# A second buffer for x, two row slots for the adjacency masks, and a new order of all engines in a four-layer graph kernel

### What does this kernel compute?

```python
h = jnp.maximum(_layernorm(x), 0.0)                      # norm0
deg = adj.sum(-1, keepdims=True)
agg = einsum('bij,bjf->bif', adj, h) / maximum(deg, EPS)
x = x + relu(einsum('bnf,of->bno', concatenate([h, agg], 2), W))

h = jnp.maximum(_layernorm(x), 0.0)                      # norm1
H = (adj != 0)                                           # Dn from H and adj[0], Be from H
# out = Dn * H (Be * H^T (h W^T)) + b, twice, 256 -> 512 -> 256, relu and layer norm between
x = x + hypergraph(layer_norm(relu(hypergraph(h, W1, b1))), W2, b2) + h

h = jnp.maximum(_layernorm(x), 0.0)                      # norm2
q, k, v = proj(h, Wq, bq), proj(h, Wk, bk), proj(h, Wv, bv)   # 8 heads of 32
attn = softmax(q @ k.T * SCALE * (adj + adj))
x = x + (attn @ v) @ Wo.T + bo

h = jnp.maximum(_layernorm(x), 0.0)                      # norm3
A = maximum(adj != 0, eye); dinv = rsqrt(A.sum(-1))
x = x + tanh((dinv * A * dinv) @ (h @ W) + b)
```

### Which lines change?

`x1` becomes two buffers that the graphs use in turn. `adj_f` shrinks from four node tiles to two slots, loaded one tile of 128 rows at a time, and the masks write their throw-away products into the slot itself instead of `m_lo`. The loads of x, adjT and the edge weights wait for fewer steps. All the tables of places are new.

```diff
@@ WHEN: place of each step in its engine's program (b * period + place, sorted) @@
     "tensor": {
-        "turn0": [-167, -166],
+        "turn0": [-166, -163],
...
-        "edges2": [-37, -34],
-        "nodes2": [-29, -28],
-        "turn2": [-21, -20],
+        "edges2": [-34, -31],
+        "nodes2": [-26, -23],
+        "turn2": [-18, -17],
...
-        "turn_ctx": [113, 114],
-        "output2": [117, 118],
-        "turn3": [119, 120],
-        "project3": [125, 126],
+        "turn_ctx": [116, 117],
+        "output2": [119, 120],
+        "turn3": [123, 124],
+        "project3": [128, 129],
...
     "vector": {
-        "norm0": [-160],
-        "masks": [-158, -157, -151, -145],
-        "turn0": [-152, -148],
-        "edge_masks": [-133, -122, -116, -105],
+        "norm0": [-187],
+        "masks": [-164, -163, -158, -152],
+        "turn0": [-156, -153],
+        "edge_masks": [-142, -141, -140, -109],
...
-        "nodes2": [-31, -30],
-        "norm2": [-25],
+        "nodes2": [-35, -32],
+        "norm2": [-31],
...
-        "value_parts": [-3, -1],
+        "value_parts": [-9, -4],
...
-        "output2": [105, 106],
-        "norm3": [107],
+        "output2": [98, 100],
+        "norm3": [101],
...
     "scalar": {
-        "apply0": [-129, -128],
-        "turn0": [-124, -121],
+        "apply0": [-140, -134],
+        "turn0": [-129, -122],
...
-        "norm2": [-18],
+        "norm2": [-19],
...
         "norm3": [88],
-        "turn3": [92, 93],
+        "turn3": [91, 92],
...
     "sync": {
-        "load_adj": [-27],
-        "load_x": [-24],
-        "load_adjT": [-23],
-        "load_adj_b": [-16],
-        "stack": [-13, -12, -10, -8],
-        "store": [-2],
+        "load_adj": [-37, -31, -29, -27],
+        "load_x": [-33],
+        "load_edge_w": [-32],
+        "load_adjT": [-30],
+        "load_adj_b": [-15],
+        "stack": [-13, -10, -9, -8],
+        "store": [1],
@@ -272,8 +273,8 @@
             return tensor[:].rearrange("p t c -> p (t c)").rearrange("p (a b) -> p a b", a=a, b=b)
 
 
-        x1 = sb("x1", [P, NTILE, D])
-        adj_f = sb("adj_f", [P, NTILE, N])
+        x1s = sb("x1", [P, 2, NTILE, D])
+        adj_f = sb("adj_f", [P, 2, N])
         adjT_f = sb("adjT_f", [P, NTILE, N])
         edge_w = sb("edge_w", [P, N])
         h01 = sb("h01", [P, NTILE, D])
@@ -292,7 +293,6 @@
         gcn_degree = sb("gcn_degree", [P, NTILE])
         fT_hi, fT_lo = sb("fT_hi", [P, DT, N], F32R), sb("fT_lo", [P, DT, N], F32R)
         m_hi, m_lo = sb("m_hi", [P, NTILE, D], F32R), sb("m_lo", [P, NTILE, D], F32R)
-        scratch = view(m_lo, DT, N)
         split_hi, split_lo = view(fT_hi, NTILE, D), view(fT_lo, NTILE, D)
         rT_hi = [fT_hi[:, 0], fT_hi[:, 1], view(m_hi, DT, N)[:, 0], view(m_hi, DT, N)[:, 1]]
         rT_lo = [fT_lo[:, 0], fT_lo[:, 1], view(m_lo, DT, N)[:, 0], view(m_lo, DT, N)[:, 1]]
@@ -341,8 +341,9 @@
         READY = len(WIDTH) + 2
 
 
-        x_loaded, adjT_loaded, adj_loaded, edge_w_loaded, adj_b_loaded = (
-            signal(n, DMA) for n in ("x_loaded", "adjT_loaded", "adj_loaded", "edge_w_loaded", "adj_b_loaded"))
+        x_loaded, adjT_loaded, edge_w_loaded, adj_b_loaded = (
+            signal(n, DMA) for n in ("x_loaded", "adjT_loaded", "edge_w_loaded", "adj_b_loaded"))
+        adj_loaded = [signal(f"adj_loaded{i}", NTILE // 2 * DMA) for i in range(2)]
         stored = signal("stored", DMA)
         PAIR_DMAS = 8
         stacked = [signal(f"stacked{i}", 2 * PAIR_DMAS * DMA) for i in range(2)]
@@ -433,6 +434,10 @@
             for stage, b, n in in_order(engine, B):
                 steps[stage](b, n)
 
+        def x1_of(b):
+
+            return x1s[:, b % 2]
+
         def cols(t):
             return slice(t * P, (t + 1) * P)
 
@@ -460,20 +465,28 @@
                 sp.dma_start(dst[:] if not isinstance(dst, bass.AP) else dst, src).then_inc(loaded, DMA)
 
             def load_x(b, _):
-                for k in range(2):
-                    wait_for_earlier_batches(sp, front.drained[k], b)
-                sp.dma_start(x1[:], x_v[b]).then_inc(x_loaded.semaphore, DMA)
+                if b >= 2:
+                    for k in range(2):
+                        wait(sp, front.drained[k], b - 1, 0)
+                sp.dma_start(x1_of(b), x_v[b]).then_inc(x_loaded.semaphore, DMA)
 
             def load_adjT(b, _):
                 wait_for_earlier_batches(sp, edge_masks_done, b)
-                for k in range(2):
-                    wait_for_earlier_batches(sp, front.drained[k], b)
+                if b >= 1:
+                    for t in (NTILE - 2, NTILE - 1):
+                        front.wait_drained(sp, b - 1, F_AGG0 + t)
                 sp.dma_start(adjT_f[:], adjT_v[b]).then_inc(adjT_loaded.semaphore, DMA)
 
-            def load_adj(b, _):
+            def load_edge_w(b, _):
                 wait_for_earlier_batches(sp, masks_done, b)
-                sp.dma_start(adj_f[:], adj_v[b]).then_inc(adj_loaded.semaphore, DMA)
                 sp.dma_start(edge_w[:], adj[b, 0].partition_broadcast(P)).then_inc(edge_w_loaded.semaphore, DMA)
+
+            def load_adj(b, t):
+                if t >= 2:
+                    wait(sp, masks_done, b, 3 * (t - 1))
+                else:
+                    wait_for_earlier_batches(sp, masks_done, b)
+                sp.dma_start(adj_f[:, t % 2], adj_v[b, :, t]).then_inc(adj_loaded[t % 2].semaphore, DMA)
 
             def load_adj_b(b, _):
                 if b == 0:
@@ -503,7 +516,8 @@
                 wait(sp, result_done, b, 2)
                 sp.dma_start(out_v[b], x3[:]).then_inc(stored.semaphore, DMA)
 
-            program(sp, "sync", {"load_x": load_x, "load_adjT": load_adjT, "load_adj": load_adj,
+            program(sp, "sync", {"load_x": load_x, "load_adjT": load_adjT,
+                                 "load_edge_w": load_edge_w, "load_adj": load_adj,
                                  "load_adj_b": load_adj_b, "stack": stack, "store": store})
             wait(sp, stored, B - 1, DMA)
 
@@ -784,7 +798,7 @@
 
             def norm0_(b, _):
                 wait(ve, x_loaded, b, DMA)
-                statistics(norm0, b, x1)
+                statistics(norm0, b, x1_of(b))
 
             def turn0(b, t):
                 u = F_TURN0 + t
@@ -805,6 +819,7 @@
 
             def update0(b, t):
 
+                x1 = x1_of(b)
                 front.wait_drained(ve, b, F_AGG0 + t)
                 nv.scalar_tensor_tensor(x1[:, t], h01[:, t], 0.0, x1[:, t], ALU.max, ALU.add).then_inc(
                     x1_done.semaphore, 1)
@@ -814,20 +829,25 @@
             def masks(b, t):
 
                 if t == 0:
-                    wait(ve, adj_loaded, b, DMA)
+                    for k in range(2):
+                        wait_for_earlier_batches(ve, front.filled[k], b)
+                    wait_for_earlier_batches(ve, base1_done, b)
                     wait(ve, edge_w_loaded, b, DMA)
-                nv.tensor_scalar(H[:, t], adj_f[:, t], 0.0, 0.0, ALU.not_equal, ALU.add,
+                wait(ve, adj_loaded[t % 2], b, (t // 2 + 1) * DMA)
+                tile = adj_f[:, t % 2]
+                nv.tensor_scalar(H[:, t], tile, 0.0, 0.0, ALU.not_equal, ALU.add,
                                  accum_out=row_count[:, t:t + 1]).then_inc(masks_done.semaphore, 1)
-                if t > 0:
-                    wait(ve, masks_done, b, 3 * t)
-                nv.scalar_tensor_tensor(scratch[:, 0], adj_f[:, t], 0.0, edge_w[:], ALU.not_equal, ALU.mult,
+                nv.scalar_tensor_tensor(tile, tile, 0.0, edge_w[:], ALU.not_equal, ALU.mult,
                                         accum_out=node_w[:, t:t + 1]).then_inc(masks_done.semaphore, 1)
-                nv.scalar_tensor_tensor(scratch[:, 1, 0:P], adj_f[:, t, cols(t)], 0.0, ident[:], ALU.not_equal,
+                wait(ve, masks_done, b, 3 * t + 2)
+                nv.scalar_tensor_tensor(tile[:, 0:P], f32(H[:, t, cols(t)]), 0.0, ident[:], ALU.not_equal,
                                         ALU.mult, accum_out=diag[:, t:t + 1]).then_inc(masks_done.semaphore, 1)
 
             def edge_masks(b, t):
 
                 if t == 0:
+                    for k in range(2):
+                        wait_for_earlier_batches(ve, front.filled[k], b)
                     wait_for_earlier_batches(ve, AT_copied, b)
                     wait(ve, adjT_loaded, b, DMA)
                 nv.tensor_scalar(HTr[:, t], adjT_f[:, t], 0.0, 0.0, ALU.not_equal, ALU.add,
@@ -903,7 +923,7 @@
                 for half in range(2):
                     s = 2 * g + half
                     last = nv.scalar_tensor_tensor(x2[:, s], halves(front.tile(u))[:, half], node_inv[:, s:s + 1],
-                                                   x1[:, s], ALU.mult, ALU.add)
+                                                   x1_of(b)[:, s], ALU.mult, ALU.add)
                 front.drain(last, u)
 
             def norm2_(b, _):
@@ -1043,6 +1063,11 @@
```

(144 more changed lines are left out.)

### What did one profiled run look like?

How to read it: one execution, slowest core, us unless ns; L and a number is a source line. 1 busy time by engine, 2 the same in 40 slices (tenths; PEclk the granted TensorE clock), 3 DMA queues, 4 the chain that set the end, 5 groups by cost and what they waited for, 6 DMA issues and landing times.

```text
span 2117.5 us, 38221 instructions
## 1 busy us (share of the span) xinstructions
PE 1710.1 (81%) x13328; PEld 1465.0 (69%) x13328; DVE 1617.4 (76%) x4347; ACT 1281.8 (61%) x3089; POOL 492.0 (23%) x539
## 2 busy tenths in 40 slices
PE   2668789798878888887898878789887878978865
PEld 2557677677767767776776777678777767777754
DVE  4349788787878878787887968788797877879573
ACT  1227566585756658475665747657574756748573
POOL 0213140322314022231403213131221312232110
PEclk8779999999999999999998999999899999999987
DMA  5023141313214131321413223131321413121130
GB/s 147 22 60 76 51 99 40 95 49 91 75 51 107 46 85 44 92 74 50 99 40 90 53 77 89 51 95 41 80 66 61 105 51 95 41 80 41 31 81 11
DMA packets 73310, 144.58 MB, mean 68 GB/s; under 512 B 10528, under 2 KB 29728, under 8 KB 73120
## 3 DMA queue, kind: packets, MB, share of 16 engines
q1 hardware_dynamic: 73120, 142.13, 25.4%
HBM read 66.59 MB, written 8.39 MB: 35 GB/s over the span
## 4 chain that ended last, share of the span: by engine, by line
PE 55%; DVE 23%; ACT 11%; issue 7%; POOL 2%; DMA 1%; SPq 1%; DVEq 0%; POOLq 0%; ACTq 0%
PE front L535 11%; PE turned L675 7%; PE mixed L690 5%; DVE probsT_lo L962 4%; PE front L524 4%; PE back L668 3%; PE front L525 3%; PE front L526 3%; PE front L574 3%; DVE norm_stats L769 3%; ACT probsT_hi L1104 3%; PE turned L535 3%; DVE masked L956 2%; PE turned L524 2%; ACT masked L1097 2%
## 5 line engine op out<-in xcount | busy, mean ns | idle before, releaser
L1104 ACT ACTIVATE probsT_hi<-turned 128x512 f16<-128x512 f32 x512 | 298.7, 590 | 221.8 <-PE mixed L690 123.7
L962 DVE SCALAR_TENSOR_TENSOR probsT_lo<-turned,probsT_hi 128x512 f16<-128x512 f32 x512 | 347.0, 686 | 95.0 <-ACT probsT_hi L1104 92.2
L956 DVE CUSTOM_DVE_ANT_0 masked<-back,adj_b 128x512 f32<-128x512 f32 x512 | 345.5, 686 | 75.7 <-PE back L668 62.8
L1097 ACT ACTIVATE masked<-masked,minus_top 128x512 f32<-128x512 f32 x512 | 370.3, 723 | 16.6
L675 PE MATMUL turned<-ident,masked 128*128 128x128 f32 x2048 | 323.5, 282 | 42.7 <-ACT masked L1097 24.8
L690 PE MATMUL mixed<-v_parts,probsT_hi 128*128 128x96 bf16 x2048 | 232.2, 209 | 109.9 <-DVE probsT_lo L962 83.0
L675 PEld LDWEIGHTS turned<-ident,masked 128*128 128x128 f32 x2048 | 237.0, 143 | 87.7 <-ACT masked L1097 40.5
L690 PEld LDWEIGHTS mixed<-v_parts,probsT_hi 128*128 128x128 f16 x2048 | 178.3, 99 | 169.8 <-issue 94.2
L690 PE MATMUL mixed<-v_parts,probsT_lo 128*128 128x96 bf16 x2048 | 229.8, 208 | 0.0
L668 PE MATMUL back<-k_stack,q_stack 128*128 128x512 f32 x512 | 218.9, 462 | 12.1 <-DVE top L956 9.0
L1163 POOL TENSOR_TENSOR norm_var<-norm_mv,eps 128x4 f32<-128x4 f32 x64 | 12.9, 202 | 808.5 <-DVE norm_mv L775 805.7
(11 more groups left out here) (179 smaller groups left out, 4549.8 us busy)
## 6 DMA issues: line engine op xcount, KB each, us to landing
adj_f<-in_adj SPq DMA_DIRECT2D x16, 1024.0 KB, 5.5
adjT_f<-in_adjT SPq DMA_DIRECT2D x16, 1024.0 KB, 6.3
adj_b<-in_adj SPq DMA_DIRECT2D x16, 1024.0 KB, 5.3
q_stack<-bT_hi SPq DMA_DIRECT2D x128, 128.0 KB, 2.3
q_stack<-bT_lo SPq DMA_DIRECT2D x128, 128.0 KB, 2.4
k_stack<-g_hi SPq DMA_DIRECT2D x128, 128.0 KB, 2.4
k_stack<-g_lo SPq DMA_DIRECT2D x128, 128.0 KB, 2.4
x<-in_x SPq DMA_DIRECT2D x16, 512.0 KB, 3.8
```

The costliest lines, as they stand in the source:

```text
L956: back.drain(nv.tensor_tensor_reduce(out=masked[:, t % SLOTS], in0=back.tile(u)[:], in1=adj_b[:, t % 4], scale=1.0, scalar=-3e38, op0=ALU. ...
L962: turned.drain(nv.scalar_tensor_tensor(probsT_lo[:, t % 2], turned.tile(t)[:], PROB_SCALE, probsT_hi[:, t % 2], ALU.mult, ALU.subtract), t)
L1097: act(masked[:, t % SLOTS], masked[:, t % SLOTS], ACT.Exp, bias=minus_top[:, t:t + 1], accum_out=prob_sum[:, t:t + 1]).then_inc(exp_done.s ...
L1104: act(probsT_hi[:, t % 2], turned.tile(t)[:], ACT.Copy, scale=PROB_SCALE).then_inc(probsT_upper.semaphore, 1)
```

### How fast was the old version?

| | |
|---|---|
| median of 3 runs | 2119.66 us (2114.66 to 2126.11) |
| profiled execution | 2119.3 us, span 2117.5 us, granted TensorE clock 0.934 |
| PE busy | 1710.1 us (81%) |
| DVE busy | 1617.4 us (76%) |
| ACT busy | 1281.8 us (61%) |
| POOL busy | 492.0 us (23%) |
| chain that ended last | PE 55%, DVE 23%, ACT 11%, issue 7% |

### What was expected?

The prediction took the seam between attentions, where TensorE waits for norm3's output, as the loose place. 1.8 + 1.5 - 0.7, about 2.6 us a seam, made 39 us over 15 seams: 2083 us, range 2050 to 2112.

### Faster or slower?

Run time went down by 3.7%.

The changed kernel takes 2038.64 us, median of 4 runs (2034.89 to 2043.35), against 2117.85 us for the kernel before in the same comparison: a ratio of 0.9629, 95% interval 0.9608 to 0.9651, 79 us less. The prediction had 2083 us, and 2050 as its lower bound.

A forecast was written before the change was run, and what follows sets the result against it.

The forecast's parts named there:

- The seam: Between two attentions, TensorE waits for norm3's output, 109.7 us in 16 waits; shortening that chain was to bring the gain.
- norm0 out of the seam: Between two attentions, norm0's statistics and application move earlier, so norm2's statistics and ctx_n can come about 1.8 us earlier.
- nodes2 behind the output product: In the seam, nodes2's second half and one next-graph transpose step fill the wait for norm3: another 1.5 us.
- Edge masks in front of the first score: Three masks of 0.68 us move where only 1.14 us were idle: up to 1 us lost there.
- norm0 among the attention tiles: norm0's 3.9 us now lie inside the attention and may cost some tenths of a us.
- The net of 2.6 us a seam: Sum for each seam, 1.8 + 1.5 - 0.7 us, giving 39 us over 15 seams.
- "Little can be taken out" of the attention: Inside the attention the engines feed each other tightly, so little gain was expected there; no size was given.
- Start and tail stay about as they are: The stretches before the first attention and at the kernel's end were to change little; no size was given.
- The finer loads: In the load program, they were to remove no wait seen as large; no gain was priced.

### Why was the prediction wrong?

The main cause of the gain is the seam between two attentions, from the end of a graph's last probability tile to the next graph's first masked score tile: 15 seams of 42.7 us became seams of 39.5, 48 of the 79 us. The rest was not forecast: about 23 us from the attentions and 12 us from the start, less 3 us at the end.

**The seam: right, a little small.** The prediction held that TensorE waits there for norm3's output (109.7 us in 16 waits; 75.9 after), and that taking norm0 of the next graph out, and putting the second half of nodes2 behind the output product, shortens that chain.
- norm0 out of the seam was priced at 1.8 us a seam. With norm0, and the first transpose step of the next graph, put back the seams grew by 2.0 us, and the kernel took 2069.1 us in place of 2038.6.
- nodes2 behind the output product, with that transpose step in the norm3 wait, was priced at 1.5 us. With nodes2 alone ahead of the product again the seams grew by 1.4 us, TensorE's wait for norm3's output was back at 104.0 us, and the kernel took 2059.1 us. The transpose step was not tried by itself.
- Edge masks in front of the first score were priced at a loss of 0.7 us. With them back in the attention the seams shrank by 0.4 us.
- norm0 among the attention tiles was to cost some tenths. It cost nothing that the cuts show: the attentions took 79.5 us without it and 79.6 with it. (39 us off 2119.7 are 2081, so the forecast of 2083 left 2 us for this.)

The net of 2.6 us a seam came out at 3.2. These three runs add up to 2.0 + 1.4 - 0.4 = 3.0. The rest may lie in a collision that the prediction did not see: in the kernel before, GpSimd's power for norm2 (the one that gives one over the standard deviation) took 1.54 us beside a mask on VectorE and 1.01 us in the changed kernel. Under the old order with only the new buffers and waits that power took 1.01 us too, and the seams were 1.0 us shorter, so the parts do not simply add. The clock seems a small part of it: granted 0.88 of full speed in the 15 seams before and 0.92 after, but TensorE's busy time in a seam fell only from 33.4 to 33.1 us.

**"Little can be taken out" of the attention: wrong.** This is the step that failed: the sum has no term for the attention, and 15 attentions gave 23 us. The diff moved the store of the finished graph in the load program, ahead of eight copies of some 0.6 us each, and the prediction did not read that line at all. In the kernel before, GpSimd stood 77.4 us in 15 waits for that store; behind it in GpSimd's program stands the last part of v, and TensorE stood 24.6 us in 15 waits before the first product with v. The kernel before with the store moved and nothing else took 2092.6 us, a ratio of 0.9888: 24 us, and its attentions fell from 81.2 to 79.6 us, where those of the changed kernel are. The changed kernel with the store put back took 2095.6 us, 57 us more: in its second attention the first product with v started 11.2 us behind the first score tile in place of 9.5, TensorE stood 2.9 us before it, and VectorE 3.7 us behind it. So the store's place is a gain of its own, and the new order leans on it.

The late store costs more in the new order than in the old one by two amounts that the traces show. TensorE's waits before the first product with v came to 46.1 us and not 24.6, and behind these longer waits its granted clock fell for part of the next 12 us: 0.72 of full speed or less in 13 of 15 attentions, where the kernel before had 1.00 in ten and 0.86 in five. TensorE's busy time rose by 31 us, from 1690.8 to 1722.2. No run parts the two. The wait was in the trace; GpSimd is busy for only 23% of the span, and that is why it was not looked at.

The edge masks are no rival to that, but not free either. The prediction names them as work that leaves the attention and puts that at nothing. With three of them put back among the attention tiles the changed kernel took 2053.5 us, and the attentions 81.2 us. The kernel before with only the store moved had them there and took 79.6. So their cost depends on the order around them, and the single runs do not add up: 30, 20, 57 and 15 us for undoing one thing each are 122, and the change brought 79. The relative order of the score, probability and context steps brought nothing: with the old one the kernel took 2033.2 us.

**"Start and tail stay about as they are": wrong by 12 us at the start.** The first score tile came at 145.9 us in place of 157.6. The largest piece could have been read. In the first graph nodes2 ends on VectorE at 125.8 us, then VectorE waits 3.8 us for the second graph's x, takes its statistics, and only at 131.4 starts those of norm2. With a second x buffer these start at 120.25 us, 0.1 us behind the end of nodes2: 5.5 us. VectorE before, and then after:

```profile
129.59 1.41 DVE L769 BATCH_NORM_STATS2 norm_stats<-x 128x6 f32<-128x256 f32 x4 [3.76 <-DMA x<-in_x]
...
131.43 1.37 DVE L769 BATCH_NORM_STATS2 norm_stats<-x 128x6 f32<-128x256 f32 x4
...
120.25 1.41 DVE L783 BATCH_NORM_STATS2 norm_stats<-x 128x6 f32<-128x256 f32 x4
```

The old order with the new buffers had its first score tile 5.0 us earlier. By the end of the inverses (64.2 and 67.6 us) another 3.4 us had been gained, 1.3 of them before the first statistics (32.5 and 33.7 us), the rest where fewer masks stand between the first layer's steps; with three edge masks put back there the first score tile came at 152.8 us, 7 us later. Another 2 us came between the inverses and the end of nodes2, where TensorE had a higher granted clock (0.86 and 0.78 of full speed over 68 to 125 us). Why it was granted wasn't tried, nor was the order of the first graph alone, and the run with the masks put back had 0.74 there, so its 7 us mix both. Some 2 us of the 12 are within what the start varies by: in the kernel before with the store moved, which leaves the first graph as it is, the first score tile came at 159.9 us, with a clock of 0.74. The 3 us that the last graph lost no run explains; the granted clock in its attention was 0.85, and 0.90 before.

**The finer loads** removed no large wait, as forecast. What the new buffers and waits brought under the old order, 26 us, came from the start (5 us), from the seams (15 us), probably in part through the shift of some hundredths of a us that parted the mask from GpSimd's power, and from the attentions (5 us), which no run here explains.

The range failed because its terms were all taken from the seam. For each engine's program, the load program included, every moved step should have been paired with who waits for it.

### What carries over to other kernels?

A lightly loaded engine that runs a fixed order can carry a wait from one queue to another: here a store held an addition on GpSimd, the addition held the subtraction behind it that makes the last part of v, and that held TensorE (24.6 us in the kernel before). When a diff rewrites an order, list for each moved step what stands behind it in the same program. And in a pipelined kernel look for the stretch in which engines wait in a chain. Work that is not part of the chain was dear there and cost nothing in the dense stretch: norm0 with its first transpose step cost 2.0 us in each seam, and norm0 cost nothing measurable among the attention tiles.

### What did the runs show of the hardware?

GpSimd and VectorE delayed each other here, and who started first decided who paid. A power on 128x4 took 1.54 us when a VectorE operation with two inputs in the on-chip memory had started 0.02 us before it (13 of the 15 seams of the kernel before), and 1.01 us in the changed kernel's first seam, where such an operation started 0.05 us behind it. (The power is GpSimd's step of the layer norm that gives one over the standard deviation.) The other way round, VectorE's cast of v took 2.85 us where GpSimd's 2.39 us addition had started 0.08 us before it, in the changed kernel's first seam; the same cast has a median of 0.69 us in the kernel before, where the late store kept that addition away, and 2.87 us in the changed kernel. In the kernel before with the store moved, the cast of the first seam started 0.01 us ahead of the addition and took 0.69 us, and the addition took 2.93. GpSimd in the changed kernel's first seam:

```profile
239.78 1.01 POOL L1193 TENSOR_TENSOR norm_rstd<-norm_var,minus_half 128x4 f32<-128x4 f32 x1
...
265.22 2.39 POOL L1233 TENSOR_TENSOR x<-x,bo_rows 128x1024 f32<-128x1024 f32 x1
```

The Trainium skill, page "SBUF — State Buffer", section "Who interferes with whom", says that the two engines contend when a VectorE instruction has two inputs in that memory and the GpSimd one reads it, or when VectorE runs in a mode that uses two ports, which a cast can enter, and that whoever issues first holds the shared ports for the whole instruction. The traces agree: the power paid 0.53 us when it came second and nothing when it came first, the cast paid 2.2 us when it came second and nothing when it came first.

TensorE's granted clock fell behind a wait in the middle of dense work. With the store late in the new order TensorE stood 46.1 us in 15 waits before the first product with v, up to 3.7 us in one, and over the stretch from 8 to 20 us behind the first score tile it was granted 0.72 of full speed or less in 13 of 15 attentions; with the store early it was granted 1.00 in all 15. In the kernel before, whose waits at that place came to 24.6 us, up to 2.6 us in one, it was 1.00 in ten attentions and 0.86 in five; waits of 1.5 us stood before both values, so the length of this one wait does not settle it.
